# Two-layer transformer on one core: an earlier hand-over to the second layer's experts, sums over heads one tile later, and two operands in TensorE's banks

### What does this kernel compute?

```python
x = x + s * g                                    # end of layer 0
xn = _layernorm(x, axis=-1)
# s: attention among the 16 heads of one token (head width 8)
q, k, v = split(einsum('bnm,fm->bnf', xn, Wqkv))
scores = einsum('bnhd,bngd->bnhg', q, k) / 8.0
out = einsum('bnhg,bngd->bnhd', softmax(scores), v)
s = einsum('bni,mi->bnm', out, Wproj) + bproj
# g: two of eight experts for each token, three matrices each
probs = softmax(xn @ gate_w.T + gate_b)
_, topi = top_k(probs, 2)
for e in range(8):
    h = relu(relu(xn @ w1[e] + b1[e]) @ w2[e] + b2[e]) @ w3[e] + b3[e]
    out = out + cw[..., e:e+1] * h
x = x + s * silu(out)
```

### Which lines change?

G1 goes from 16 to 14. The exponentials of the first G1 tiles are written to banks 4 and 5 of TensorE's memory in place of SBUF, and so their partial scores use bank 3 alone. The means of layer 1 are written to bank 7. Sums over heads are made three tiles behind the projection throughout, in one bank; in every fourth later tile they stand behind the first expert step, and `heads_out` opens VectorE's tile. The tail has one turn more. The expert outputs have six buffers in place of four. Core of the diff:

```diff
-G1 = 16
+G1 = 14
-        return [n for n in range(NTILE) if n + (3 if n < G1 + 3 else 2) == g]
+        return [n for n in range(NTILE) if n + 3 == g]
-        return {NTILE: range(0, 3), NTILE + 1: range(3, 7), NTILE + 2: range(7, NB)}.get(g, ())
+        return {NTILE + 1: range(0, 4), NTILE + 2: range(4, 8), NTILE + 3: range(8, NB)}.get(g, ())
-        y2 = [part(P) for _ in range(4)]
+        y2 = [wm[:, k // 2, k % 2, :] for k in range(6)]
+        def weights_of(g):
+            return banks[4 + g % 2][:, 0:H * H] if g < G1 else A[g % 2]
...
-                av_(A[g % 2], S[g % 2], ACT.Exp, scale=0.125).then_inc(b_a.sem, 1)
+                av_(weights_of(g), S[g % 2], ACT.Exp, scale=0.125).then_inc(b_a.sem, 1)
...
-                mean_var(c * CH, (c + 1) * CH)
+                mean_var(c * CH, (c + 1) * CH, banks[7][:, c * CH:(c + 1) * CH])
-                v.scalar_tensor_tensor(nmr_all[:, t_], mv_all[:, t_, 0], -1.0, rstd_all[:, t_], ALU.mult, ALU.mult).then_inc(norm_ready, 1)
+                v.scalar_tensor_tensor(nmr_all[:, t_], banks[7][:, t_], -1.0, rstd_all[:, t_], ALU.mult, ALU.mult).then_inc(norm_ready, 1)
...
             def weigh_v(g):
-                a_b = A[g % 2].rearrange("p (h g) -> p g h", h=H).unsqueeze(3).to_broadcast([P, H, H, HD])
+                a_b = weights_of(g).rearrange("p (h g) -> p g h", h=H).unsqueeze(3).to_broadcast([P, H, H, HD])
...
             def tile1(g):                        # VectorE
+                if G1 < g <= NTILE and on_pe(g - 1):
+                    maxima(g - 1)
+                    less_maxima(g - 1)
+                for i in range(NB):
+                    if g == i * TB + TB + 3:
+                        heads_out(i)
                 if g < NTILE:
                     product(g)
-                    if g == i * TB + TB + 2 + late(i):
-                        heads_out(i)
...
             def rows_T3(k):                      # TensorE
                 pe.wait_ge(d_x[k % NX2], (k // NX2 + 1) * 16)
+                if k in (1, 2):
+                    pe.wait_ge(b_avv.sem, b_avv.at(G1 - 3 + k, 1))
...
             def tile1(g):                        # TensorE
-                for n in summed_in(g):
-                    sum_heads(n)
-                if g < NTILE and on_pe(g):
+                if g <= G1 + TB or g % TB != 3:
+                    for n in summed_in(g):
+                        sum_heads(n)
+                if g < G1:
                     sum_parts(g)
+                    parts_back(g)
                 for k in steps(g)[:1]:
                     expert_step(k)
-                if g < NTILE and on_pe(g):
-                    parts_back(g)
+                if g > G1 + TB and g % TB == 3:
+                    for n in summed_in(g):
+                        sum_heads(n)
+                if G1 <= g < NTILE and on_pe(g):
+                    sum_parts(g)
...
                 for k in steps(g)[1:]:
                     expert_step(k)
+                if G1 <= g < NTILE and on_pe(g):
+                    parts_back(g)
...
-            for g in range(NTILE + 3):
+            for g in range(NTILE + 4):
```

More of the change, by code:

```diff
@@ L115, in summed_in @@
     def summed_in(g):
-        return [n for n in range(NTILE) if n + (3 if n < G1 + 3 else 2) == g]
+        return [n for n in range(NTILE) if n + 3 == g]
     def gates(g):
-        return {NTILE: range(0, 3), NTILE + 1: range(3, 7), NTILE + 2: range(7, NB)}.get(g, ())
-    def heads_bank(i):
-        return 5 if i == 1 else 7
+        return {NTILE + 1: range(0, 4), NTILE + 2: range(4, 8), NTILE + 3: range(8, NB)}.get(g, ())
     ctx = ExitStack()
@@ L339, in two_layers @@
         d_w = [sem(f"d_w{u}") for u in range(NW2)]
-        d_sc = [sem(f"d_sc{u}") for u in range(4)]
+        d_sc = [sem(f"d_sc{u}") for u in range(6)]
         d_T = signal("d_T")
@@ L446, in load_rows @@
                 if k >= NX2:
-                    sp.wait_ge(d_sc[(k - NX2) % 4], ((k - NX2) // 4 + 1) * 16)
+                    sp.wait_ge(d_sc[(k - NX2) % 6], ((k - NX2) // 6 + 1) * 16)
                 sp.dma_start(x2s[k % NX2], xs2_v[k]).then_inc(d_x[k % NX2], 16)
@@ L468, in _ @@
                     load_rows(k + 4)
-            for u in range(4):
-                sp.wait_ge(d_sc[u], len(range(u, NT2, 4)) * 16)
+            for u in range(6):
+                sp.wait_ge(d_sc[u], len(range(u, NT2, 6)) * 16)
             for c in range(NX):
@@ L556, in scatter2 @@
                 pool.sem_inc(pool_turn, 1)
-                nc.gpsimd.indirect_dma_start(gs2, bass.IndirectOffsetOnAxis(x2s[k % NX2][:, P:P + 1].bitcast(i32), 0), y2[k % 4], None,
-                                             bounds_check=ntok - 1, oob_is_err=False).then_inc(d_sc[k % 4], 16)
+                nc.gpsimd.indirect_dma_start(gs2, bass.IndirectOffsetOnAxis(x2s[k % NX2][:, P:P + 1].bitcast(i32), 0), y2[k % 6], None,
+                                             bounds_check=ntok - 1, oob_is_err=False).then_inc(d_sc[k % 6], 16)
             row_weights()
@@ L568, in _ @@
                 weigh_v(g)
-                while sent <= min(steps(g)[-1] - 2 if steps(g) else NT2 - 1, NT2 - 1):
+                while sent <= (min(steps(g)[-1] - 2, NT2 - 1) if steps(g) else NT2 - 1):
                     scatter2(sent)
                     sent += 1
+            while sent < NT2:
+                scatter2(sent)
+                sent += 1
             for i in range(NB):
@@ L734, in copy_parts @@
                 act.wait_ge(b_racc.sem, b_racc.at(sums_on_pe(g), 0))
-                av_(Rs[g % 2], banks[3 + g % 2 if g < G1 else 0][:, 0:2 * P], ACT.Copy).then_inc(b_rcp.sem, 1)
+                av_(Rs[g % 2], banks[3 if g < G1 else 0][:, 0:2 * P], ACT.Copy).then_inc(b_rcp.sem, 1)
             def spread_rd(i):
@@ L762, in tile1 @@
                     expert_step(k)
+                if G1 <= g < NTILE and on_pe(g):
+                    copy_parts(g)
                 for i in range(NB):
@@ L767, in tile1 @@
                         copy_rd(i)
+                    if g == i * TB + TB + 3:
+                        copy_s(i)
                 for k in steps(g)[1:]:
@@ L771, in tile1 @@
                     exps(g)
-                for i in range(NB):
-                    if g == i * TB + TB + 2 + late(i):
-                        copy_s(i)
             def tanh1(i):
@@ L805, in stats, with mean_var @@
                     v.bn_stats(st_all[:, t, :], x_all[:, t, :])
-            def mean_var(t0, t1):
+            def mean_var(t0, t1, means=None):
                 me, qe, mo, qo = (st_all[:, t0:t1, n] for n in (1, 2, 4, 5))
@@ L817, in mean_var @@
                 link(v.tensor_tensor(mean, me, mo, ALU.add))
-                link(v.tensor_scalar(mean, mean, 0.5, None, ALU.mult))
+                link(v.tensor_scalar(mean if means is None else means, mean, 0.5, None, ALU.mult))
             for c in range(NX):
@@ L1060, in denominators @@
                 dve.wait_ge(b_a.sem, b_a.at(g, 1))
-                own_at["den"] = own.add(v.tensor_reduce(den[:, g % TB * H:(g % TB + 1) * H], A[g % 2].rearrange("p (h g) -> p h g", h=H), X, ALU.add))
+                own_at["den"] = own.add(v.tensor_reduce(den[:, g % TB * H:(g % TB + 1) * H], weights_of(g).rearrange("p (h g) -> p h g", h=H), X, ALU.add))
             def weigh_v(g):
@@ L1079, in heads_out @@
                 dve.wait_ge(b_os.sem, b_os.at(i * TB, TB))
-                v.tensor_tensor(oT1, banks[heads_bank(i)][:, :], rdT, ALU.mult).then_inc(b_oT.sem, 1)
+                v.tensor_tensor(oT1, banks[7][:, :], rdT, ALU.mult).then_inc(b_oT.sem, 1)
             def weigh_second(k):
                 dve.wait_ge(d_ya.sem, d_ya.at(k, 1))
-                if k >= 4:
-                    dve.wait_ge(d_sc[k % 4], k // 4 * 16)
-                v.scalar_tensor_tensor(y2[k % 4], banks[3 + k % 3][:, 2 * P:3 * P], x2s[k % NX2][:, P + 2:P + 3], ya[k % 2], ALU.mult, ALU.add).then_inc(d_y.sem, 1)
+                if k >= 6:
+                    dve.wait_ge(d_sc[k % 6], k // 6 * 16)
+                v.scalar_tensor_tensor(y2[k % 6], banks[3 + k % 3][:, 2 * P:3 * P], x2s[k % NX2][:, P + 2:P + 3], ya[k % 2], ALU.mult, ALU.add).then_inc(d_y.sem, 1)
             def gate1(i):
@@ L1230, in tile1 @@
                         inverses(i)
-                    if g == i * TB + TB + 2 + late(i):
-                        heads_out(i)
-                if 1 <= g <= NTILE and on_pe(g - 1):
+                if 1 <= g <= G1:
                     maxima(g - 1)
@@ L1423, in sum_parts @@
                     for d in range(HD):
-                        r = mm(banks[3 + g % 2 if g < G1 else 0][:, n * P:(n + 1) * P], p3[:, n * P:(n + 1) * P, d], ident[:, :],
+                        r = mm(banks[3 if g < G1 else 0][:, n * P:(n + 1) * P], p3[:, n * P:(n + 1) * P, d], ident[:, :],
                                is_transpose=True, start=(d == 0), stop=(d == HD - 1))
@@ L1455, in sum_heads @@
                 if t == 0 and i >= 1:
```

(11 more changed lines are left out.)

### What did one profiled run look like?

How to read it: one execution, slowest core, us unless ns; L and a number is a source line. 1 busy time by engine, 2 the same in 40 slices (tenths; PEclk the granted TensorE clock), 3 DMA queues, 4 the chain that set the end, 5 groups by cost and what they waited for, 6 DMA issues and landing times.

```text
span 1104.9 us, 21652 instructions
## 1 busy us (share of the span) xinstructions
PE 905.9 (82%) x6507; PEld 787.5 (71%) x6508; DVE 792.5 (72%) x1524; ACT 495.5 (45%) x1439; POOL 567.8 (51%) x397
## 2 busy tenths in 40 slices
PE   0759999799999999954854888699998999988951
PEld 0335555499999999953833777588888888888840
DVE  6737777556666666649758999577777887777865
ACT  1326666443434343424611222355655656655622
POOL 0164555112222222233203888477787788887785
PEclk9889999899999999985556999799999999999975
DMA  9999000001111111124002111345545455545246
GB/s 255 233 222 134 26 26 29 15 26 37 36 36 33 36 31 32 36 67 98 1 0 79 38 43 39 77 116 139 135 132 147 130 139 150 142 128 147 77 116 189
DMA packets 117992, 98.67 MB, mean 89 GB/s; under 512 B 12121, under 2 KB 111333, under 8 KB 117920
## 3 DMA queue, kind: packets, MB, share of 16 engines
q1 hardware_dynamic: 108608, 80.84, 30.9%
q0 software_dynamic: 9312, 16.94, 4.9%
HBM read 65.76 MB, written 34.26 MB: 91 GB/s over the span
## 4 chain that ended last, share of the span: by engine, by line
PE 54%; POOL 11%; issue 11%; DVE 9%; DMA 7%; ACT 3%; SPq 3%; POOLq 0%; DVEq 0%; ACTq 0%
PE bank L1337 12%; PE bank L1348 11%; POOL xs L552 7%; PE bank L1458 5%; PE bank L1291 4%; PE bank L1292 4%; DMA gs<-work 3%; PE bank L1271 3%; DMA xs<-work 2%; PE bank L1398 2%; PE bank L1390 2%; DVE bank L1048 2%; POOL gs L557 2%; PE bank L1384 2%; SPq L420 2%
## 5 line engine op out<-in xcount | busy, mean ns | idle before, releaser
L534 POOL TENSOR_TENSOR work<-work 128x2048 f32<-128x2048 f32 x48 | 195.6, 4075 | 62.4 <-ACT work L724 42.5
L517 POOL DMA_INDIRECT gs<-work x72 | 71.1, 987 | 200.6 <-DVE work L971 196.4
L1458 PEld LDWEIGHTS bank<-ident,work 128*128 128x128 f32 x1024 | 117.7, 144 | 54.3 <-issue 37.1
L1458 PE MATMUL bank<-ident,work 128*128 128x128 f32 x1024 | 126.5, 278 | 29.8 <-DVE work L1080 21.4
L1041 DVE TENSOR_TENSOR work<-bank,work 128x2048 f32<-128x2048 f32 x64 | 146.0, 2282 | 0.2 <-ACT work L730 0.2
L1337 PE MATMUL bank<-work 128*128 128x128 f32 x1152 | 142.1, 277 | 0.0
L1348 PE MATMUL bank<-wts,work 128*128 x1152 | 140.2, 275 | 0.0
L1337 PEld LDWEIGHTS bank<-work 128*128 128x128 f32 x1152 | 136.3, 194 | 0.0
L1348 PEld LDWEIGHTS bank<-wts,work 128*128 128x128 f32 x1152 | 134.2, 192 | 0.0
L552 POOL DMA_INDIRECT xs<-wts,pos_i x64 | 82.9, 1295 | 37.7 <-issue 19.2
L557 POOL DMA_INDIRECT gs<-work x91 | 90.8, 998 | 21.0 <-issue 18.8
(11 more groups left out here) (216 smaller groups left out, 1864.4 us busy)
## 6 DMA issues: line engine op xcount, KB each, us to landing
work<-in_wl SPq DMA_DIRECT2D x182, 193.5 KB, 2.6
wts<-gs SPq DMA_DIRECT2D x16, 512.0 KB, 7.0
xs<-work SPq DMA_DIRECT2D x13, 458.5 KB, 13.7
work<-xs SPq DMA_DIRECT2D x91, 65.5 KB, 2.5
xs<-work SPq DMA_DIRECT2D x8, 580.5 KB, 12.7
work<-xs SPq DMA_DIRECT2D x72, 64.5 KB, 1.8
x_all<-in_x SPq DMA_DIRECT2D x8, 512.0 KB, 7.3
out<-x_all SPq DMA_DIRECT2D x16, 256.0 KB, 2.3
```

The lines of the kernel that those rows point to most:

```text
L534: nc.gpsimd.tensor_tensor(av[g % 2].rearrange("p (g h d) -> p g h d", g=H, h=H), a_b, v_b, ALU.mult).then_inc(b_avp.sem, 1)
L1458: last = mm(banks[heads_bank(i)][:, t * P:(t + 1) * P], av[n % 2][:, g * P:(g + 1) * P], ident[:, :], is_transpose=True, start=(g == 0), s ...
```

### What were the times without the change?

| What | Value |
|---|---|
| Median of three runs | 1104.72 us |
| The profiled execution: its time, its span | 1106.7 us, 1104.9 us |
| Busy: TensorE (PE), its weight loads (PEld) | 905.9 us (82%), 787.5 us |
| Busy: VectorE (DVE), ScalarE (ACT), GpSimd (POOL) | 792.5, 495.5, 567.8 us |
| Chain that ended last, by engine | PE 54%, POOL 11%, issue 11%, DVE 9%, DMA 7%, ACT 3% |
| First layer-1 scatter of GpSimd (L552), and the last | 595.68 us, 696.84 us |
| Mean of the 64 scatters of L552; their busy time | 1295 ns; 82.9 us |
| First transpose of expert rows (L1378) | 700.96 us |
| First gate of the tail (L1093) | 1069.68 us |
| 720 to 1040 us, TensorE busy in its 40 us stretches | 34.8 to 38.3 us, granted clock 1.00 |

### What did the forecast say?

It took VectorE to bound the statistics and TensorE the later tiles, with expert steps starting when GpSimd's scatters landed. 1104.7 - 20 (scatters) - 9 (means) - 14 (later tiles) + 7 (tail) = 1069 us, 1052 to 1087 in 8 of 10.

### Did it help?

New time over old: 1.0019, so close to no change.

The changed kernel took 1106.66 us in the median (1105.66 to 1109.19, 17 runs) beside 1104.6 us before (1101.75 to 1106.74, 17 runs): a ratio of 1.0019, 95% interval 1.0012 to 1.0027, so 0.2% slower. The profiled execution spans 1104.1 us after, 1104.9 us before. Two large gains are in the trace, and something gave them back.

The account below looks back on a forecast made before the run.

Parts of the forecast that it names:

- GpSimd's 64 scatters meet VectorE's weights\*v and last until it ends: Before the expert steps: collisions hold 21 us of scatter time; with the weights in a bank the scatters end 20 us sooner.
- The multiplication of means waits on GpSimd's sum: Statistics: it takes 1.705 us on eight columns; means in a bank return up to 12 us, counted as 9.
- TensorE bounds a later tile: Later tiles, 7.62 us each: summing a tile later removes TensorE's 17.3 us wait for `heads_out`; 14 us less over 46 tiles.
- GpSimd's floor of 6.8 us a tile: Later tiles: GpSimd's own work and gaps of 0.7 take some 6.8 us, so a tile can't fall far below 7.2.
- Tail, two more tiles without experts and the slower tiles 14 and 15: End: two added tiles, some 12 us, against 8.5 us idle for the gather; with one more turn and slower tiles, 7 us charged.
- The way to slower: Later tiles: GpSimd's buffer, freed a tile later, locks it to TensorE; at 8.6 us a tile, about 1128 us; slower 0.04.

### Why was the prediction wrong?

The forecast was 1069 us, with a chance of 0.03 for a time within 0.5% of the kernel before; measured were 1106.66 us beside 1104.6. The main cause: in one tile of four of the later stage the change lets TensorE send the partial scores that it added up back at the end of its tile, and lets VectorE's next tile begin with the maxima of these scores. VectorE then stood idle for 4.07 us in each block of four tiles, and TensorE waited for VectorE in the tiles that followed (46.6 us in 320, against 6.7 before). A block took 32.57 us in place of 30.4. With the old order of the scores on all engines and all else as changed, a block took 30.0 us and the kernel 0.977 of the time before; the changed kernel took 1.002 of it. So this one order cost 2.5%, about the whole of what the rest of the change gains; that the two nearly cancelled is chance. With the old order 0.977 x 1104.6 = 1079 us may be expected, still 10 us above the forecast.

Point by point:

- *GpSimd's 64 scatters meet VectorE's weights\*v and last until it ends; with the weights in a bank they end 20 us sooner.* Right in cause and size. A scatter that met it ended not with it but 0.83 us behind it (684.71 against 683.88 us), which changes nothing in the sum. The mean of the scatters fell from 1.295 to 0.962 us, worth 21.4 us at the first expert transpose; with the weights put back in SBUF alone the mean was 1.279 us and the kernel took 1.8% more than the changed one. The Trainium skill's page "SBUF — State Buffer", section "Who interferes with whom", states that a VectorE instruction with two SBUF inputs contends with a GpSimd instruction that reads SBUF. The trace agrees, if it is SBUF's side of the scatter that is held up, which no run separates. The same section reports a probe in which VectorE's `tensor_tensor` did not stall a DMA; here the scatter, the instruction with which GpSimd issues one, took up to 2.69 us in place of 0.96 beside a `tensor_tensor` with two SBUF inputs, and the measurement decides.
- *The multiplication of means waits on GpSimd's sum, VectorE bounds the statistics, and the means in a bank save 9 us.* Right in kind, sized a little low: the eight chunks came 10.9 us closer together, and with the means in a bank as the only change to the kernel before, it took 1100.42 us beside 1112.4 us. The 13.4 us by which the loop started sooner hold 1.6 us from ahead of this stage.
- *TensorE bounds a later tile, and its 17.3 us of waiting for `heads_out` (VectorE's scaling of a block's sums) come back when the sums are made a tile later: 14 us less over 46 tiles.* This is the step that failed. The wait went, and nine blocks of four tiles took 19.6 us more. TensorE's 92% (295.2 of 320 us busy) was read as a bound, and only the one move of the sums was followed; the new places of the score return and the maxima stood in the same diff and were given no price. Nor was the 14 us there to be had: with the sums put back to two tiles behind, TensorE's wait for `heads_out` returned (15.2 us in 320), its wait for VectorE's expert outputs fell by 24.5 us, and a block took 32.25 us in place of 32.57. With the old score order and the sums still three behind, a block took 30.0 us against 30.4 before: 0.4 us where 14 us over 46 tiles asked for 1.2. TensorE then waited 24.5 us in 320 for VectorE's expert outputs, VectorE 34.5 us for ScalarE and ScalarE 41.3 us for the expert step's transposes on TensorE. I read this as a ring of waits through the three engines, in which a wait taken out at one point comes up at another; no run shows the ring by itself. GpSimd's floor of 6.8 us a tile (with gaps of 0.7; 19.3 / 42 = 0.46 in the groups before) held nothing up: a block of 30.0 us is 7.5 us a tile.
- *Tail, two more tiles without experts and the slower tiles 14 and 15 cost 7 us.* Low by half: 6.2 us in the hand-over (from the first expert transpose to the first of the nine blocks) and 8.2 us at the end. Two of the same 4.07 us waits stand in the hand-over, and with the old score order it took 51.5 us, against 56.4 as changed and 50.1 before, so most of its loss has the main cause too. The end (from the nine blocks on) took 88.9 us with the old order, 88.5 as changed and 80.3 before: its loss has another cause, likely the two more tiles and the turn, which no run tested alone.
- *The way to slower, GpSimd and TensorE locked through the product buffer.* It foresaw slower tiles, for the wrong reason. GpSimd did wait 64.3 us in 320 for TensorE's sums; with the sums two tiles behind again this fell to 6.4 us and the kernel took 1.0025 of the time before; with the old score order alone it was still 41.5 us, and the kernel took 0.977. So this wait was nearly all slack.

The predicted terms were -20, -9, -14 and +7; the trace has -21.4, -13.4, +19.6 and +14.4. The gains ahead of the expert steps were real and at least as large as forecast, the later tiles had the wrong sign, and the end and the hand-over cost twice what was charged.

### What carries over to other kernels?

When a diff moves several things in a loop of in-order engines, follow each result from the engine that sends it to the instruction that takes it: here a return placed last in one engine's tile met a consumer placed first in another's. An engine that is 92% busy need not be the bound, as here; ask, for a wait that is to be removed, which engine would be late next. Here it was enough to move either end: the maxima alone or the return alone brought back 2.1 to 2.2 of the 2.6 us that both together brought to each block.

### What did the runs show of the hardware?

A small VectorE operation with two inputs in SBUF, started beside a GpSimd sum over SBUF, ended with that sum: a 128x8 multiplication took a median of 2.18 us, and 0.166 us with one input in a bank.

The delay did not vanish wholly with the means' bank, part of it moved. The first operation of the next mean, a 128x8 `tensor_tensor` with both inputs in SBUF, took 0.17 us in seven of eight chunks before and 0.56 to 0.57 us in six of eight after, since it now meets the sum that the multiplication used to wait out. In the timeline after, the sum ends at 505.41 us and the operation at 505.44:

```profile
503.06 2.35 POOL L528 TENSOR_TENSOR x_all<-x_all,s_all 128x1024 f32<-128x1024 f32 x1 [2.71 <-DVE s_all L1016]
503.13 0.17 DVE L1030 SCALAR_TENSOR_TENSOR work<-bank,rstd_all 128x8 f32<-128x8 f32 x1
...
504.88 0.56 DVE L818 TENSOR_TENSOR mv_all<-st_all 128x8 f32<-128x8 f32 x1
```

Over all eight chunks, groups of VectorE after, 484 to 562 us (258 ns in the mean before):

```profile
L818 DVE TENSOR_TENSOR mv_all<-st_all 128x8 f32<-128x8 f32 x8 | 4.4, 552 | 0.3
```
